# Rounding a table's high plane by casting DMAs, and moving digits, weights and gathered sums between engines

**Profiler page.** How to read it: one execution, slowest core, us unless ns; L and a number is a source line. 1 busy time by engine, 2 the same in 40 slices (tenths; PEclk the granted TensorE clock), 3 DMA queues, 4 the chain that set the end, 5 groups by cost and what they waited for, 6 DMA issues and landing times.

```text
span 695.1 us, 15131 instructions; the slowest of 8 cores (692.5 to 695.1 us)
## 1 busy us (share of the span) xinstructions
PE 602.6 (87%) x5950; PEld 483.8 (70%) x5950; DVE 647.1 (93%) x450; ACT 653.8 (94%) x491; POOL 436.4 (63%) x213
## 2 busy tenths in 40 slices
PE   1888998889898889998988989999888899998986
PEld 1667767768677667676676776776766777766764
DVE  8899999999999999999999999999999999999922
ACT  3899999999999999999999999999999999999960
POOL 7888888888888888888888888588700000000000
PEclk9989999999999999999999999999999999999999
DMA  6272743544444346345445454364344334541600
GB/s 167 77 236 76 231 114 115 167 143 151 143 148 159 95 143 202 97 159 162 147 142 161 120 162 146 95 196 132 121 155 134 115 116 127 183 136 67 200 28 1
DMA packets 27735, 95.03 MB, mean 137 GB/s; under 512 B 6231, under 2 KB 8129, under 8 KB 27666
## 3 DMA queue, kind: packets, MB, share of 16 engines
q1 hardware_dynamic: 19410, 85.69, 38.2%
q0 software_dynamic: 6448, 6.67, 4.4%
q10 hardware_dynamic: 1808, 1.71, 0.9%
HBM read 94.04 MB, written 0.00 MB: 135 GB/s over the span
## 4 chain that ended last, share of the span: by engine, by line
DVE 47%; issue 22%; PE 18%; ACT 11%; DVEq 1%; DMA 1%; ACTq 0%
DVE hot_high L598 21%; DVE hot_low L598 11%; DVE planes L624 10%; ACT counts L554 8%; PE acc L408 7%; PE slots L386 5%; PE acc L412 3%; ACT planes L524 3%; DVE hot_low L617 2%; DVE bag_part L639 2%; PE hidden L453 2%; DVE high L582 1%; DVE low L588 1%; PE hidden L423 1%; DMA idx<-pair_idx 1%
## 5 line engine op out<-in xcount | busy, mean ns | idle before, releaser
L554 ACT ACTIVATE counts<-slots 128x1568 fp32r<-128x1568 uint8 x384 | 544.2, 1538 | 14.5 <-PE slots L386 13.2
L369 POOL DMA_INDIRECT rows_in<-tables,bag_idx_sb x200 | 427.2, 2136 | 61.8 <-issue 53.4
L408 PE MATMUL acc<-counts,planes 128*128 128x256 f32 x2016 | 314.0, 296 | 2.9 <-ACT feat_t L535 2.2
L386 PE MATMUL slots<-hot_low,hot_high 115*128 115x98 bf16 x3072 | 209.3, 210 | 83.6 <-ACT counts L554 60.4
L386 PEld LDWEIGHTS slots<-hot_low,hot_high 115*128 115x128 bf16 x3072 | 160.4, 99 | 170.0 <-issue 150.3
L408 PEld LDWEIGHTS acc<-counts,planes 128*128 128x128 f32 x2016 | 261.0, 191 | 5.2 <-issue 5.2
L598 DVE TENSOR_TENSOR hot_high<-iota,high 114x4096 bf16<-114x4096 uint16 x96 | 219.4, 2285 | 0.0
L598 DVE TENSOR_TENSOR hot_low<-iota,low 114x3136 bf16<-114x3136 uint16 x96 | 171.6, 1787 | 6.6 <-PE slots L386 5.2
L624 DVE TENSOR_TENSOR planes<-raw,planes 128x1792 fp32r<-128x1792 f32 x72 | 145.8, 2026 | 17.8 <-ACT planes L524 15.7
L524 ACT ACTIVATE planes<-raw 128x1792 fp32r<-128x1792 f32 x72 | 125.6, 1745 | 6.8 <-PE acc L408 6.8
L617 DVE TENSOR_SCALAR hot_low<-hot_low 50x3136 bf16<-50x3136 bf16 x96 | 93.7, 976 | 10.2
(11 more groups left out here) (32 smaller groups left out, 36.6 us busy)
## 6 DMA issues: line engine op xcount, KB each, us to landing
raw<-tables SPq DMA_DIRECT2D x72, 896.0 KB, 6.6
raw<-tables SPq DMA_DIRECT2D x24, 448.0 KB, 5.5
w<-ow_counted SPq DMA_DIRECT2D x24, 256.0 KB, 3.6
rows_in<-tables,bag_idx_sb POOLq DMA_INDIRECT x200, 4.9
idx<-pair_idx SPq DMA_DIRECT2D x12, 114.0 KB
raw<-dw_t ACTq DMA_DIRECT2D x1, 1024.0 KB, 8.3
w<-dense_t ACTq DMA_DIRECT2D x1, 512.0 KB, 4.8
w<-ow_gathered SPq DMA_DIRECT2D x4, 128.0 KB, 3.7
```

What stands on the lines that cost most here:

```text
L369: pool.indirect_dma_start(rows_in[:, m % GROUP_RING, j * D:(j + 1) * D], None, all_rows, bass.IndirectOffsetOnAxis(ap=bag_idx[:, n:n + 1], ...
L386: last = pe.matmul(slots[:, step % SLOTS, i * STRIDE:i * STRIDE + LOW], hot_high[0:K1, r % HOTS, pair // 2, :, pair % 2], hot_low[0:K1, r ...
L408: mm = pe.matmul(acc[:, 0:NB], planes[:, split % RING, first + r, :, :].rearrange("p s d -> p (s d)").bitcast(F32R), counted_row(t, a, r). ...
L554: act.activation(stored(t, k).bitcast(F32R).rearrange("p a r (i s) -> p a r i s", s=2), src, ACT.Copy) \
```

**Starting point.**

| what | before |
|---|---|
| median of 3 runs | 696.29 us (695.52 to 700.03) |
| span of the profiled execution, slowest core | 695.1 us (the eight cores: 692.5 to 695.1) |
| TensorE matmul busy | 602.6 us, 87% |
| TensorE weight load busy | 483.8 us, 70% |
| VectorE busy | 647.1 us, 93% |
| ScalarE busy | 653.8 us, 94% |
| GpSimd busy | 436.4 us, 63% |
| granted clock, mean | 0.992 to 0.995 of full speed |
| chain that ended last | VectorE 47%, issue 22%, TensorE 18%, ScalarE 11% |
| additions of gathered rows on VectorE | 15.5 us in the group of 32 |
| high digits on VectorE | 6.7 us |

**Task.**

```python
def _mlp(x, w1, b1, w2, b2):
    h = jax.nn.relu(x @ w1.T + b1)
    return jax.nn.relu(h @ w2.T + b2)
# dense_features (2048, 512), sparse_features (26, 2048, 50) in 0..12499, emb_tables (26, 12500, 64)
dense_x = _mlp(dense_features, d_w1, d_b1, d_w2, d_b2)            # 512 -> 512 -> 64
pooled = jax.vmap(lambda tbl, idx: jnp.take(tbl, idx, axis=0).sum(axis=1))(emb_tables, sparse_features)
emb_x = jnp.transpose(pooled, (1, 0, 2)).reshape(B, -1)
features = jnp.concatenate([dense_x, emb_x], axis=1)             # (2048, 27 * 64)
logits = _mlp(features, o_w1, o_b1, o_w2, o_b2)                   # 1728 -> 512 -> 1
```

**Change tried.** A piece has 21 rows, so a table has 4 split pieces and the last 14 rows. The host stores each split piece by column (64 columns of 21 rows), and the raw tile, the planes and TensorE's weights follow; a weight load now steps 21 elements of 4 bytes. The high plane is written by a DMA that GpSimd issues, SBUF to SBUF, whose cast to float32r rounds; the planes have a ring of 3. ScalarE makes the high digits, and it weights the second bags in one round of four. The gathers accumulate into `bag_part` in the DMA, in two sets of 5 per unit of 128 rows, and wait for the set's previous DMAs; TensorE sums both sets. GpSimd issues gathers and casts in an order fixed at build time.

```diff
-PIECE = 4 * ROW_BLOCK
+PIECE = 3 * ROW_BLOCK
+ACT_ROUND = 1
-RING = 2
+RING = 3
-ACT_LEAD = 4
+GATHER_LEAD = 14
-GROUP_RING = 6
-ADDS = GROUPS - 1
+SETS = 2
+GROUP_STEPS = 9
+def slot_free_step(n):
+    if n < RING:
+        return 4 if rows_of(split_piece(n))[0] < rows_of(DENSE_PIECE)[0] else 15
+    return piece_due(split_piece(n - RING)) + PIECE // ROW_BLOCK
...
-        raw = sb("raw", [P, LOW, D], F32)
-        planes = sb("planes", [P, RING, PIECE, PLANES, D], F32)
+        raw = sb("raw", [P, LOW * D], F32)
+        planes = sb("planes", [P, RING, PLANES, PIECE * D], F32)
...
+            def gather(n):
+                m, j = divmod(n, GROUP)
+                g, k = divmod(m, GROUPS)
+                if j == 0 and k >= SETS:
+                    pool.wait_ge(set_landed[set_of(m)], 16 * GROUP * groups_before(m))
+                elif j == 0 and g >= 2:
+                    pool.wait_ge(gathered_summed, g - 1)
+                pool.indirect_dma_start(bag_part[:, set_of(m), j * D:(j + 1) * D], None, all_rows,
+                                        bass.IndirectOffsetOnAxis(ap=bag_idx[:, n:n + 1], axis=0),
+                                        compute_op=ALU.bypass if k < SETS else ALU.add) \
+                    .then_inc(set_landed[set_of(m)], 16)
+            def round_piece(n):
+                m = split_piece(n)
+                pool.wait_ge(piece_loaded[m % PIECES], 16 * (m // PIECES + 1))
+                if n >= RING:
+                    pool.wait_ge(rows_summed, blocks_through(split_piece(n - RING)))
+                pool.dma_start(planes[:, n % RING, 0, :].bitcast(F32R), piece_of(m)).then_inc(high_landed[n % RING], 16)
+            gathers = 0
+            for n in range(NS * SPLITS):
+                while gathers < GATHERS * BAG and GROUP_STEPS * gathers < GROUP * (slot_free_step(n) + GATHER_LEAD):
+                    gather(gathers)
+                    gathers += 1
+                round_piece(n)
...
-                        mm = pe.matmul(acc[:, 0:NB], planes[:, split % RING, first + r, :, :].rearrange("p s d -> p (s d)").bitcast(F32R),
+                        mm = pe.matmul(acc[:, 0:NB], planes[:, split % RING, :, :].rearrange("p s (d r) -> p (s d) r", r=PIECE)
+                                       [:, :, first + r].bitcast(F32R),
...
+            def split_high(t):
+                act.wait_ge(idx_loaded, 16 * (t // IDX_TABLES + 1))
+                if t >= 2:
+                    act.wait_ge(hots_set, 2 * ROUNDS * (t - 1))
+                act.activation(high[0:IDX_ROWS, t % 2, :], idx[0:IDX_ROWS, t % IDX_TABLES, :], ACT.Copy,
+                               bias=-(LOW - 1) / (2 * LOW), scale=1.0 / LOW).then_inc(high_set, 1)
...
+            def weight_second(r):
+                second = hot_low[HALF:IDX_ROWS, r % HOTS, :, :, :].rearrange("p b l e -> p (b l e)")
+                act.wait_ge(hots_set, 2 * r + 1)
+                act.activation(second, second, ACT.Copy, scale=SECOND).then_inc(act_weighted, 1)
...
-            pieces = 0
+            split_high(0)
             for i in range(COUNTED_STEPS):
-                while pieces < NS * SPLITS and piece_due(split_piece(pieces)) <= i + ACT_LEAD:
-                    round_piece(pieces)
-                    pieces += 1
                 take_counts(i)
+                if i % CHUNKS == 5 and i // CHUNKS + 1 < NS:
+                    split_high(i // CHUNKS + 1)
+                if i % CHUNKS == ROUND_CHUNKS * ACT_ROUND - 2:
+                    weight_second(i // CHUNKS * ROUNDS + ACT_ROUND)
...
-                dve.wait_ge(piece_rounded, n + 1)
-                dve.tensor_tensor(planes[:, n % RING, 0:rows, 1, :].bitcast(F32R), raw[:, first:first + rows, :],
-                                  planes[:, n % RING, 0:rows, 0, :], ALU.subtract) \
+                dve.wait_ge(high_landed[n % RING], 16 * (n // RING + 1))
+                dve.tensor_tensor(planes[:, n % RING, 1, :].bitcast(F32R), piece_of(m), planes[:, n % RING, 0, :],
+                                  ALU.subtract) \
                     .then_inc(piece_split, 1)
...
-                weight_second(r)
+                if i != ACT_ROUND:
+                    weight_second(r)
```

More of the change, by code:

```diff
@@ L81 @@
 FIRST_HIDDEN = DENSE_LAST + 8
-DENSE_PIECE = PIECES - 2
+DENSE_PIECE = PIECES - 3
 GATHERS = GATHERED * UNITS
@@ L125, in piece_due, with groups_before, set_of @@
     return CHUNKS * (m // PIECES + 1) + LATE + rows_of(m)[0] // ROW_BLOCK
+def slot_free_step(n):
+    if n < RING:
+        return 4 if rows_of(split_piece(n))[0] < rows_of(DENSE_PIECE)[0] else 15
+    return piece_due(split_piece(n - RING)) + PIECE // ROW_BLOCK
 def unit_step(g):
[L130 to L137, removed]
+    return GROUP_STEPS * GROUPS * (g + 1) + ROUND_CHUNKS
+def groups_before(m):
+    g, k = divmod(m, GROUPS)
+    return GROUPS // SETS * (g // 2) + k // SETS
+def set_of(m):
+    g, k = divmod(m, GROUPS)
+    return SETS * (g % 2) + k % SETS
 def schedule():
@@ L191, in build @@
         bag_idx = sb("bag_idx_sb", [P, GATHERS * BAG], I32)
-        rows_in = sb("rows_in", [P, GROUP_RING, GROUP * D], F32)
-        bag_part = sb("bag_part", [P, GROUP * D], F32)
-        base = bag_part[:, 0:GATHERS * BAG].bitcast(I32)
+        bag_part = sb("bag_part", [P, 2 * SETS, GROUP * D], F32)
+        base = bag_part[:, 0, 0:GATHERS * BAG].bitcast(I32)
         dense_out = sb("dense_out", [D + 1, NB], F32)
@@ L211, in build @@
         idx_loaded = sem("idx_loaded")
-        digits_set = sem("digits_set")
+        high_set = sem("high_set")
+        low_set = sem("low_set")
         piece_loaded = [sem(f"piece_loaded{i}") for i in range(PIECES)]
-        piece_rounded = sem("piece_rounded")
+        high_landed = [sem(f"high_landed{i}") for i in range(RING)]
         piece_split = sem("piece_split")
@@ L217, in build @@
         weighted_second = sem("weighted_second")
+        act_weighted = sem("act_weighted")
         slot_filled = sem("slot_filled")
@@ L226, in build @@
         rows_ready = sem("rows_ready")
-        group_landed = [sem(f"group_landed{i}") for i in range(GROUP_RING)]
-        group_added = sem("group_added")
+        set_landed = [sem(f"set_landed{i}") for i in range(2 * SETS)]
         dense_loaded = sem("dense_loaded")
@@ L245, in build @@
         x_t = w1[:, :, :].rearrange("p a o -> p (a o)").rearrange("p (b n) -> p b n", b=4)
-        late_rows = raw[:, rows_of(DENSE_PIECE)[0]:, :].rearrange("p l d -> p (l d)")
+        late_rows = raw[:, rows_of(DENSE_PIECE)[0] * D:]
         dw1 = [late_rows[:, b * DI:(b + 1) * DI] for b in range(4)]
@@ L268, in counted_row, with piece_of @@
             return counts[:, a, r, :, :] if t % 2 == 0 else counts[:, :, r, a, :]
+        def piece_of(m):
+            first, rows = rows_of(m)
+            return raw[:, first * D:(first + rows) * D]
         def feature_rows(f):
@@ L285, in load_idx @@
                 if i >= 1:
-                    sp.wait_ge(digits_set, 2 * IDX_TABLES * i)
+                    sp.wait_ge(low_set, IDX_TABLES * i)
                 sp.dma_start(idx[0:IDX_ROWS, :, :], pair_idx[i]).then_inc(idx_loaded, 16)
@@ L297, in load_piece @@
                     sp.wait_ge(dense_product, 5)
-                sp.dma_start(raw[:, first:first + rows, :],
-                             tables[m // PIECES].rearrange("(p l) d -> p l d", l=LOW)[:, first:first + rows, :]) \
+                sp.dma_start(piece_of(m), tables[m // PIECES].rearrange("(p l) d -> p (l d)", l=LOW)
+                             [:, first * D:(first + rows) * D]) \
                   .then_inc(piece_loaded[q], 16)
@@ L362, in _ @@
             all_rows = tables.rearrange("t v d -> (t v) d")
[L363 to L371, removed]
@@ L372, in _ @@
-            for i in range(GROUP_RING):
-                pool.wait_ge(group_landed[i], 16 * GROUP * len(range(i, GATHERS * GROUPS, GROUP_RING)))
+            def gather(n):
+                m, j = divmod(n, GROUP)
+                g, k = divmod(m, GROUPS)
+                if j == 0 and k >= SETS:
[6 more added lines that the diff above has]
+                    .then_inc(set_landed[set_of(m)], 16)
@@ L375, in _ @@
+            for n in range(gathers, GATHERS * BAG):
+                gather(n)
+            for i in range(2 * SETS):
+                pool.wait_ge(set_landed[i], 16 * GROUP * GROUPS // SETS * len(range(i // SETS, GATHERS, 2)))
         @block.tensor
@@ L379, in count_chunk @@
                 r = step // ROUND_CHUNKS
-                if step % ROUND_CHUNKS == 0:
-                    pe.wait_ge(weighted_second, r + 1)
+                if step % ROUND_CHUNKS == 0 and r % ROUNDS == ACT_ROUND:
+                    pe.wait_ge(hots_set, 2 * (r + 1))
+                    pe.wait_ge(act_weighted, r // ROUNDS + 1)
+                elif step % ROUND_CHUNKS == 0:
+                    pe.wait_ge(weighted_second, r - (r + ROUNDS - 1 - ACT_ROUND) // ROUNDS + 1)
                 if step >= SLOTS:
@@ L411, in sum_rows @@
```

(41 more changed lines are left out.)

**Forecast.** The prediction took VectorE and ScalarE together to bound the kernel: both fall by some 42 to 49 us, which gives 654 us, and 15 us for late casts and new waits makes 669 us, range 650 to 712 us.

**After the run.** New time over old: 1.2918, so slower.

The changed kernel takes 900.23 us (median of 4 runs, 899.33 to 900.65) against 696.42 us: 1.2918 times the time before, with a 95% interval of 1.2903 to 1.2933. That is 204 us slower.

A forecast was written before the change was run, and what follows sets the result against it.

The forecast's parts named there:

- VectorE and ScalarE bound the kernel, so what they lose comes off the span.: Whole span of 695.1 us: VectorE (647.1) and ScalarE (653.8) bound it; both fall by some 42 to 49 us.
- the 606 forecast: VectorE's busy time: loses weightings (23.4 us), gathered-row additions (15.5) and high digits (6.7); subtractions cost 4 more.
- ScalarE's sum: ScalarE's busy time: loses 72 roundings, 125.6 us; takes 24 weightings, 70 us, and digits, 7 us: about 605 us.
- the condition that TensorE keeps up: What VectorE and ScalarE lose comes off the span as long as TensorE (602.6 us busy) and GpSimd keep up.
- TensorE at 603 us is as busy as the other two, and its step of 84 bytes goes with late casts and new waits into a term of 15 us.: On TensorE: waits hide less well and weights load in 84-byte steps; 15 us put on late casts and new waits.
- The strongest way to a slower kernel is GpSimd, with casts as dear as gathers, 735 us.: On GpSimd: casts at 2.14 + 0.3 us delay subtractions, ending near 735 us; chance of slower by over 1%: 0.22.
- The work taken off gives 654 us, and late casts and new waits add 15.: Whole span: VectorE's and ScalarE's fall alone gives 654 us; 15 us for late casts and new waits gives 669 us.

**Why the direction and the size were wrong.**

The forecast was 669 us, somewhat faster than before. The main cause of the loss, shown: TensorE's weight loads of the split rows step over 84 bytes from element to element. Seven of them took 0.90 us with packed columns and take 1.75 us, 288 times, and TensorE's busy time went from 602.6 to 835.8 us. With the layout by column put into the kernel before and nothing else, it took 874.82 us in place of 697.22; with the loads packed again in the changed kernel and nothing else (they then take other elements, so the sums are not the reference's), 804.3 us in place of 900.23. With the layout by row back in the changed kernel, which gives packed loads and the right sums, it took 829.5 us.

Point by point:

- *VectorE and ScalarE bound the kernel, so what they lose comes off the span.* Right for the kernel before (its slices stand at nine tenths from the third on, not from the second), and VectorE's work was taken off as reckoned: VectorE at 610.5 us busy against the 606 forecast, the subtraction of 1344 elements at 1.556 us against 1.56, ScalarE's weighting at 2.81 us against 2.9. ScalarE's sum missed, 645.1 us against 605. Its count copies, no longer back to back, count 562.5 us in place of 544.2. And the sum took off the roundings at their full 125.6 us, although copies and roundings had overlapped: the two groups add up to 669.8 us, more than the 653.8 us for which ScalarE was busy. None of this came off the span, because the condition that TensorE keeps up failed.
- *TensorE at 603 us is as busy as the other two, and its step of 84 bytes goes with late casts and new waits into a term of 15 us.* This is the step that failed. The stride was named and not priced. It cost 288 x 0.85 = 245 us of load time, and TensorE's busy time rose by 233 us where its slack was 92 us (695.1 less 602.6). The Trainium skill, in SBUF — State Buffer, section "Door 1: The DMA port swizzle", says that accesses within one 16-byte line run at full bandwidth if a line takes at least two of them, that each access that crosses to a new line pays, and that one can stride for free over four float32 elements. The loads of this case agree with the need for two accesses to a line: with steps of 4 and 8 bytes they averaged 191 and 205 ns, with 16 and 80 bytes, one element to a line, 330 and 332 ns. Read as a step of four elements the last part does not hold here, since that step, 16 bytes, costs the whole.
- *The strongest way to a slower kernel is GpSimd, with casts as dear as gathers, 735 us.* Wrong in mechanism: a cast took GpSimd 0.863 us, inside the range of 0.73 to 1.5 us that the forecast used, and GpSimd was idle 330 us just before the casts, nearly all of it waiting for TensorE to free a slot. Taking out four fifths of the gathers, in a kernel with packed loads, was worth 9 us.
- *The work taken off gives 654 us, and late casts and new waits add 15.* This term was wrong beside the loads too, and TensorE hid it at first. With the loads packed the changed kernel still took 804.3 us, 1.152 times the time before, so the term would have had to be 150 us. In order of removal: 32 us went when ScalarE made the next table's high digits after the first step and not the sixth (VectorE had stood 105.6 us for them), 11 us when VectorE took the weightings back, 23 us when ScalarE rounded in place of the casting DMAs. The last 41 us agree with the piece size: pieces of 21 rows with a ring of 3, put alone into the kernel before, made it 741.8 us in place of 697.66. Two subtractions then meet in one round of four steps, VectorE waits 45.9 us for ScalarE's rounding in place of 15.7, and TensorE waits 70.1 us for VectorE in place of 19.1. Reducing the busy time of two full engines does not help if their work is also placed where each waits for the other.

These shares were measured in one order and overlap; their sizes would differ in another. Casts landed 4.1 us after their issue at the median of the changed kernel; why VectorE waited 64 to 92 us for them once the digits were early is shown in part. With digits early and all weightings on VectorE, one on the chain that ended last landed 8.6 us after its issue, while the DMA engines were busy throughout and moved 320 GB/s, for it and for the next table's pieces. What each of the two streams adds was not separated, nor was either from the late freeing of slots: with ScalarE rounding and no casts, VectorE still waited 54.3 us for the high plane. The run with pieces of 21 did not separate the pieces from the ring of 3, and it had a smaller ring for the gathered groups, for which GpSimd waited 103.3 us; no wait of TensorE in it names the gathered rows.

**What to carry to other kernels.**

When a change alters the layout of a matmul's stationary operand, price the weight load first: compare its elements' step with 16 bytes (for float32r here, 8 bytes cost almost nothing and 16 the whole), multiply by the count of loads, and set that against TensorE's slack. Work moved to an engine with room still has a place in that engine's order; look up which consumer waits for it and at what step. And a different piece size moves every wait tied to it, so run it alone before building on it.

**What the runs showed of the hardware.**

The cost of a strided weight load jumps once and then stays: 191, 205, 330 and 332 ns on average at steps of 4, 8, 16 and 80 bytes, for 128 columns of float32r. Steps between these, and other types, were not run.

A casting DMA within SBUF pays for short runs. With 21 runs of 256 bytes per partition in place of one of 5376, its queue's packets took 94.9% of the DMA engines' span in place of 27.1%, for the same 72.74 MB, and GpSimd's issue 1608 ns in place of 863. Yet this kernel was only 25 us slower than the one with packed loads and long runs.

TensorE's granted clock fell in one stretch behind a short wait. In the kernel with packed loads TensorE stood 2.67 us for VectorE up to 410.42 us. The windows around it (us, busy us and count, granted clock, DMA share, GB/s) show the stretch behind at 0.58 of full speed, near the lower level of 1.2 GHz, and the one after that at 2.4 GHz again; DMA traffic was highest in the slow stretch too:

```profile
402.00:409.00 7.00, 5.59 (x60) 1.00 0.51 142
410.30:414.40 4.10, 3.98 (x30) 0.58 1.04 399
414.40:420.00 5.60, 5.60 (x66) 1.00 0.83 287
```

In the slow stretch seven packed loads took 1.41 and 1.59 us in place of 0.90. Over the whole kernel the matmuls of split rows were busy 339.2 us in place of 314.0 before, and the cores' mean clock was 0.934 to 0.961. Where ScalarE rounded and no casts ran, it was 0.986 to 0.990 although TensorE's busy share was about the same (82% beside 79%); whether the waits or the traffic lower it was not told apart.
